# A ViT tower (token convolutions, L1 attention, routed experts): x loaded a pair ahead, 59 instead of 56 shared units, new slots

**Profile.** The page is one execution under the profiler, slowest core; times in us unless marked ns, Lnnn a source line. Parts: engine busy times, 40 slices in busy tenths (PEclk is TensorE's granted clock), DMA queues, the critical chain, the costliest instruction groups (busy, mean ns, idle before and its releaser), DMA issues.

```text
span 3923.8 us, 62787 instructions
## 1 busy us (share of the span) xinstructions
PE 3487.9 (89%) x15200; PEld 1807.2 (46%) x15200; DVE 3383.7 (86%) x4758; ACT 2720.3 (69%) x4801; POOL 2610.8 (67%) x2340
## 2 busy tenths in 40 slices
PE   5898989999889989889998899898899988998886
PEld 4444444444445444445444454444454444544433
DVE  4988889888888888888888888888888888988995
ACT  1677667767767767677676677676776776776774
POOL 2777666766666676667666666766677666667774
PEclk8989989999999999999998999999999999999998
DMA  1767666666666666666666666666667666667774
GB/s 54 148 128 140 126 125 136 129 138 128 126 137 134 131 135 127 130 130 129 137 132 123 136 133 131 137 125 130 131 132 139 131 127 134 133 131 139 139 148 85
DMA packets 192475, 508.47 MB, mean 130 GB/s; under 512 B 67990, under 2 KB 126230, under 8 KB 155448
## 3 DMA queue, kind: packets, MB, share of 16 engines
q0 software_dynamic: 73728, 469.79, 60.6%
q1 hardware_dynamic: 118712, 38.26, 4.8%
HBM read 10.79 MB, written 2.10 MB: 3 GB/s over the span
## 4 chain that ended last, share of the span: by engine, by line
PE 60%; DVE 11%; issue 10%; ACT 8%; DMA 5%; SPq 3%; POOL 1%; ACTq 1%; DVEq 0%; POOLq 0%
PE psU L367 31%; DVE S L754 7%; PE psC L380 6%; PE psZ L460 5%; DMA xin<-in_x 4%; PE psC L388 4%; PE psC L399 3%; ACT absd L559 3%; SPq L297 3%; PE psZ L437 2%; ACT kT L632 2%; PE psZ L501 2%; PE psZ L495 2%; PE psZ L454 1%; DVE S L765 1%
## 5 line engine op out<-in xcount | busy, mean ns | idle before, releaser
L754 DVE TENSOR_REDUCE S<-psU 128x16 f32<-128x1024 f32 x2304 | 2754.9, 1216 | 364.7 <-PE psU L367 343.7
L367 PE MATMUL psU<-flat,kT 99*128 99x512 bf16 x8192 | 2437.9, 404 | 247.4 <-DVE S L754 159.3
L559 ACT ACTIVATE absd<-psU 128x1024 f32<-128x1024 f32 x1792 | 1833.1, 1023 | 691.4 <-PE psU L367 678.1
L992 POOL TENSOR_TENSOR absd<-absd 128x1024 f32<-128x1024 f32 (+4 forms) x1024 | 1742.1, 1701 | 185.7 <-DMA absd<-absd 144.9
L367 PEld LDWEIGHTS psU<-flat,kT 99*128 99x128 bf16 x8192 | 743.3, 102 | 1348.7 <-DVE S L754 558.1
L976 POOL DMA_DIRECT2D absd<-absd x512 | 452.3, 883 | 632.1 <-ACT absd L559 593.5
L380 PE MATMUL psC<-c1in,w 128*128 128x256 f32 (+1 forms) x960 | 352.7, 456 | 20.1 <-DVE c1in L795 20.1
L399 PEld LDWEIGHTS psC<-c3in,w 128*128 128x128 f32 x1280 | 245.2, 206 | 164.7 <-DVE c3in L795 56.5
L399 PE MATMUL psC<-c3in,w 128*128 128x128 f32 x1280 | 274.2, 302 | 49.4 <-DVE c3in L795 49.4
L765 DVE TENSOR_REDUCE S<-absd 128x64 f32<-128x512 f32 (+2 forms) x512 | 311.3, 608 | 7.3 <-POOL absd L992 7.3
L460 PE MATMUL psZ<-P,v 128*128 128x256 f32 x1024 | 297.6, 383 | 0.8 <-ACT P L667 0.8
(11 more groups left out here) (127 smaller groups left out, 2468.1 us busy)
## 6 DMA issues: line engine op xcount, KB each, us to landing
absd<-absd POOLq DMA_DIRECT2D x288, 1024.0 KB, 7.7
absd<-absd POOLq DMA_DIRECT2D x192, 768.0 KB, 6.6
flat<-qparts SPq DMA_DIRECT2D x3072, 8.0 KB, 3.4
absd<-absd POOLq DMA_DIRECT2D x32, 512.0 KB, 4.8
xin<-in_x SPq DMA_DIRECT2D x32, 192.0 KB, 5.5
out_h<-result SPq DMA_DIRECT2D x32, 64.0 KB, 1.7
w<-in_w SPq DMA_DIRECT2D x1, 1280.0 KB
w<-in_w SPq DMA_DIRECT2D x1, 960.0 KB, 5.3
```

Of the source, the lines that this page charges most:

```text
L367: mm = nc.tensor.matmul(psU[:, slot % PLACES, hf], kT[0:99, b, hd, hf, :], flat[0:99, half % HALVES, :, lo:lo + 32], start=True, stop=True)
L559: nc.scalar.activation(absd[:, c % GROUPS, :, u], psU[:, slot % PLACES], ACT.Abs).then_inc(a_abs, 1)
L754: nc.vector.tensor_reduce(S[:, b, hd, SB * c:SB * c + SB], psU[:, slot % PLACES].rearrange("p a s w -> p s a w"), AX.XY, ALU.add, apply_ab ...
L992: nc.gpsimd.tensor_tensor(lo, lo, hi, ALU.add).then_inc(a_tree, 1)
```

**Timings so far.**

| | before |
|---|---|
| time, median of 3 | 3925.82 us (3923.77 to 3932.99) |
| profiled execution, its own time | 3925.79 us |
| span in the profile | 3923.8 us |
| PE (matmul) busy | 3487.9 us, 89% |
| DVE busy | 3383.7 us, 86% |
| ACT busy | 2720.3 us, 69% |
| POOL busy | 2610.8 us, 67% |
| mean granted TensorE clock | 0.928 |
| queue of the accumulating DMA | 469.79 MB, 60.6% of 16 engines' span |
| queue of the other DMA | 38.26 MB, 4.8% |
| chain that ended last | PE 60%, DVE 11%, issue 10%, ACT 8%, DMA 5%, SPq 3% |

**Task.**

```python
def tok(x):                                   # [64, 128, 64, 3]
    h = layernorm(x) * g0 + b0
    h = relu(conv2d(h, conv1_w, conv1_b));  h = layernorm(h) * g0 + b0
    h = relu(conv2d(h, conv2_w, conv2_b));  h = layernorm(h) * g1 + b1
    h = relu(conv2d(h, conv3_w, conv3_b))     # 256 channels, two halves side by side
    return (layernorm(h) * g1 + b1) @ out_w + out_b  # [64, 128, 64]

def attn(x):                                  # 8 heads of 64
    q, vf, vb = split(x @ wqv.T + b);  k = x[:, :, None, :] * wk
    a = -sum_w |q[b,s,h,w] - k[b,t,h,w]| / 8
    a = softmax(concat(a, zeros row), over s)[:, :t]
    o = sum over heads of (a^T-weighted vf + a-weighted vb)
    y = o * sigmoid(1.702 * o)
    return x + y @ fanin_w.T + fanin_b

def ffn(x):                                   # 32 experts, top 1, hidden 16
    e = argmax(x @ router_w.T + router_b)
    return relu(relu(x @ W1[e] + b1[e]) @ W2[e] + b2[e])

h = tok(x)
h = h + attn(layernorm(h))
h = h + ffn(layernorm(h))
```

**Patch.** The load of x for pair i + 3 is issued in iteration i after the refill that follows slot 15, instead of that for pair i + 2 at the start of iteration i; the loop of SyncE is split accordingly. The copy of x into PSUM stands in slot 2 instead of slot 5. A memset of a spare tile that only incremented a semaphore becomes a plain increment. 59 units of a pair are shared instead of 56, and the slots of nearly all small jobs move.

```diff
-SHARED = [(0, 2, 4, 6), (0, 2, 4, 6), (1, 4, 7), (1, 3, 5), (0, 2, 4, 6), (0, 2, 4, 6), (0, 2, 4, 6), (0, 2, 4, 6),
-          (0, 2, 4, 6), (0, 2, 4, 6), (0, 4), (1, 3, 5), (0, 2, 4), (0, 2, 4, 6), (0, 3, 6), (1, 3, 5)]
+SHARED = [(0, 2, 4, 6), (0, 2, 4, 6), (0, 2, 4, 6), (0, 3, 6), (0, 2, 4, 6), (0, 2, 4, 6), (0, 2, 4, 6), (0, 2, 4, 6),
+          (0, 2, 4, 6), (0, 2, 4, 6), (3, 6), (1, 3, 5), (0, 2, 4, 6), (0, 2, 4, 6), (0, 3, 6), (0, 2, 4, 6)]
...
-KQ_AT = dict(k=0, part1=7, rest1=5, part2=20, part3=17, kTa=25, kTb=30, q=13, qpart1=13, qrest1=13, qpart2=27,
-             qpart3=34)
-AT_AT = dict(vf=0, vb=8, exp=16, exp_len=9, rden=24, scale=30, scale_len=11, turna=41, turnb=44, pv=47, pv_len=7,
-             half=52, sum=53, tanh=54, gate=57)
+KQ_AT = dict(k=1, part1=11, rest1=12, part2=15, part3=13, kTa=25, kTb=30, q=13, qpart1=12, qrest1=13, qpart2=23,
+             qpart3=22)
+AT_AT = dict(vf=0, vb=8, exp=17, exp_len=12, rden=28, scale=31, scale_len=11, turna=42, turnb=44, pv=47, pv_len=7,
+             half=52, sum=53, tanh=56, gate=58)
 SECOND = 66
-EX_AT = dict(fan=60, h2=60, rstd=56, x=68, turn=70, route=76, pick=75, turnoh=81, hida=84, hidb=86, out=89, back=99)
-NORM_AT = dict(stat=0, rstd=11, x=18, turn=27, hx=73)
-HAND_AT = dict(xT=9, hx=60)
-TOK_AT = dict(copy=5, a=9, conv1=20, len1=22, b=44, conv2=54, len2=11, c=68, conv3=78, len3=29, d=108, turn=120,
-              out=124, root=0, gap=7)
+EX_AT = dict(fan=59, h2=60, rstd=57, x=64, turn=69, route=75, pick=75, turnoh=80, hida=82, hidb=86, out=89, back=101)
+NORM_AT = dict(stat=0, rstd=5, x=15, turn=28, hx=73)
+HAND_AT = dict(xT=10, hx=67)
+TOK_AT = dict(copy=2, a=10, conv1=20, len1=22, b=43, conv2=54, len2=11, c=65, conv3=78, len3=31, d=109, turn=121,
+              out=125, root=2, gap=7)
...
             def prologue():
                 load_x(1)
+                load_x(2)
...
-            def iteration(i, late=True, tokens=True, ahead=True):
-                if tokens:
-                    load_x(i + 2)
+            def iteration(i, late=True, more=True, ahead=True):
                 for j in range(4 * CHUNKS):
                     half = j + HALVES
                     if half < 4 * CHUNKS or ahead:
                         sp.wait_ge(made, SLOTS * i + 4 * (j + 1))
                         load_flat(half // (2 * CHUNKS) % 2, half % (2 * CHUNKS))
+                    if j == 3 and more:
+                        load_x(i + 3)
                     if j == 27 and late:
                         store(i - 1)
...
-            program(sp, prologue, iteration, epilogue)
+            prologue()
+            iteration(0, late=False)
+            with sp.Fori(1, PAIRS - 3) as i:
+                iteration(i)
+            iteration(PAIRS - 3, more=False)
+            iteration(PAIRS - 2, more=False)
+            iteration(PAIRS - 1, more=False, ahead=False)
+            epilogue()
...
                 dve.wait_ge(sm, after("stat1"))
-                nc.vector.memset(spare[:, :], 0.0).then_inc(sm, 1)
+                dve.sem_inc(sm, 1)
```

More of the change, by code:

```diff
@@ L171, in vit_tower @@
         one = sb("one", [T, 1])
-        spare = sb("spare", [T, 1])
         xin = sb("xin", [T, 2, 3 * J])
```

**Estimate beforehand.** The prediction saw PE, DVE, ACT and POOL all without much slack, so short stalls of an emptying engine reach PE. Gains of 55 + 20 + 3 = 78 us off 3925.8 gave 3848 us, range 3785 to 3905.

**After the run.** Change in run time: -3.6%.

| | before | changed |
|---|---|---|
| time, median of 3 | 3925.82 us | 3785.73 us (3775.15 to 3788.81) |
| ratio | 1 | 0.9635 (0.9611 to 0.9658) |
| PE, DVE, ACT, POOL busy | 89%, 86%, 69%, 67% | 90%, 87%, 74%, 72% |
| mean granted TensorE clock | 0.928 | 0.950 |

The account below looks back on a forecast made before the run.

Parts of the forecast that it names:

- The sum of three gains: Whole kernel: 55 us for x, 20 us for the shared units and 3 us for the memsets, 78 us in all.
- its small term for the units: Three more units per pair go from DVE to ScalarE; PE waits less for DVE, 20 us gained.
- the term for x, 55 us: Pair's start: copy waits for x in 29 of 32 pairs; loading a pair ahead gains 49 to 61 us.
- The new slots, set at zero: Moved slots of the small jobs in a pair: counted as zero gain, with a wide error.
- The memsets, set at 3 us: Six memsets of 0.06 us per pair: 12 us of DVE time, about 3 us on the path.
- The other side that the prediction weighed: ScalarE's jobs between evictions PE needs: 96 us more waiting against 55 us gained, ending at 3967 us; chance of slower 0.08.

**Why the prediction had the sign and missed the size.**

The prediction said 3848 us, 78 us less, within 3785 to 3905. Measured are 140 us less by the medians, 3785.73 us, at the very bottom of the range; by the ratio, 0.9635 (0.9611 to 0.9658), the middle is 3783 us, just out of it. The sum of three gains was right in direction and 62 us short, and its small term for the units hides a gain and a loss of some 90 us each. One step after another, the runs give 110 us for x, 39 for the new slots, 1 for the units, and nothing measurable for the increments.

**The main cause is the stall of ScalarE for x, and it cost 110 us.** With the load alone moved a pair ahead, the kernel took 3814.34 us, ratio 0.972 (0.9703 to 0.9736). With nothing but the copy's slot moved from 5 to 8, the load as late as before, it took 3834.1 us, 92 us less: the copy's wait of 75.8 us had become 2.1 us. So the place was right, and what had to go was the wait, not the load's place in the queue.

**The step that failed: the term for x, 55 us, from the idle time alone.** The prediction took 1.7 to 2.1 us of idle PE and DVE a pair for the whole loss. That size was right for the idle time and wrong for the whole. The slots 8 to 15 behind the stall shrank by 4.5 us a pair (10.77 to 6.28). Idle PE gives 1.8 us of it (2.35 to 0.55). The rest is TensorE's clock, which the prediction left out: behind the hole the granted clock was at the lower level, 1.2 instead of 2.4 GHz, for 5.9 us of these slots in the mean, and PE was busy there for 8.42 us, against 5.73 us for the same matmuls in the kernel without the stall. The mean clocks of the whole span have the same sign: 0.928 is 2 x (1 - 0.928) x 3924 = 565 us at the lower level, 0.959 with the load moved is 2 x (1 - 0.959) x 3811 = 312 us. Not all of it cost time: slots 16 to 31 had 7.0 us a pair at the lower level before and 3.3 us after the load was moved, and took 17.1 and 17.2 us. The trace before had the sign of it: a granted clock of 0.75 in the very stretch behind the stall, 2001.6 to 2012.1 us.

The Trainium skill, "TensorE: Matmul & The Clock Gate", section "HAM oscillation — how this bites in real kernels", reckons the loss of throttled time as that time x (1 - 1.2/2.4), half of it. By that rule 5.9 us cost an estimated 2.9 us. The trace agrees in slots 8 to 15, where 4.5 us less 1.8 us of idle leaves 2.7 us. In slots 16 to 31 it does not: 3.7 us more at the lower level, by that rule an estimated 1.9 us, cost nothing there.

**The new slots, set at zero, gave 39 us** (3814.34 to 3775.32 us at 56 units, both with the load moved), most of it in slots 72 to 87, which went from 17.7 to 15.7 us a pair. There the time at the lower clock, 4.6 us a pair, fell to none, and PE's busy time from 15.8 to 14.0 us. Which of the moved jobs did that was not tried. The prediction set this term at nothing without a reason, with only a wide error beside it.

**The three more shared units, set at 20 us, gave nothing, because they made ScalarE's loop too long.** With the load moved and the new slots, 59 units instead of 56 changed 3775.32 us into 3774.15 us; in the old slots they cost 77 us. The reasoning was right as far as it went: where PE waited for DVE, the slots 16 to 31 and 104 to 127, a pair got 3.7 us shorter, and PE's waits for DVE there fell from 3.8 to 1.6 us. But ScalarE's loop grew from 270 to 276 instructions (16 accumulator reads a turn not counted), and from then on ScalarE stood 3.65 us behind the loop's branch at each turn instead of 0.22 us, with 161 instead of 19 packets in an instruction queue. The first 16 slots of a pair took 16.1 instead of 12.2 us, again by the lower clock for the most part: it held for 8.2 us of them instead of none, PE was busy 3.3 us longer and idle 0.6 us longer. With the changed kernel's loop cut to 266 instructions, by taking out waits that were already met and no work, the kernel with 59 units took 3683.05 us, ratio 0.9387 (0.937 to 0.9405): the gap was 0.24 us, the queue 19 packets, and some 97 us (0.0248 of 3926) were given back. So in the measured change some 90 us of gain from the units (0.9615 to 0.9387, the increments among it) were lost again to the refetch. The loss also needed the place of the last unit: with the last row of shared units put back, 58 in all, the gap was 3.88 us and yet the kernel took 3728.69 us, 51 to 57 us less than the changed one.

The Trainium skill, "Runtime: NRT & Kernel Launch", section "Instruction fetch mechanics", says that a taken branch whose target is not in the engine's present window of code forces a DMA fetch before it goes on. This trace agrees, with 3.65 us for the gap. That page of the Trainium skill gives most engines room for 512 instructions, in blocks of 256. By that figure alone all these loops would fit. Measured here, there was no refetch with 266 and 270 instructions and one at each turn with 274, 276 and 278, in loops that begin at slightly different places of the program. Whether length or place decides was not separated.

**The memsets, set at 3 us, gave nothing measured**: with memsets 0.9603 (0.9579 to 0.9628), with increments 0.9635 (0.9611 to 0.9658).

**The other side that the prediction weighed, slower because ScalarE's jobs and units collide, came half true.** It named ScalarE as the engine that PE would come to wait for, and PE's waits for it rose (69.9 to 109.8 us by the matmuls, 241.2 to 344.1 us by the weight loads). The units' own time was not the cause: with them all in place and the loop short, the kernel is the fastest of all that ran. Even with the units in the old slots, where they cost most, the moved load kept the time 28 us under that of before by the ratio, 0.9928 (0.9902 to 0.9954).

What stays open: what exactly lets the clock fall (in the changed kernel it was low within slots 0 to 15 in 24 of 27 pairs, not in all), and why a kernel with 56 units and a loop made longer by met waits lost only 24 us with the same gap of 3.66 us, about 9 of them (0.29 us in each of 29 turns) in the slots behind the gap. That its last unit of a pair stands a slot earlier and the clock stayed high is what the trace shows; that this is the reason was not tried by itself, though the kernel with the last row put back points the same way.

**What to carry to other kernels.**

Price a stall by the stretch behind it, not by its idle time: where the granted clock is below 1 behind the hole, the matmuls there run at the lower clock, and where PE is what the others wait for, that time comes back too when the hole closes (2.7 us a pair here, beside 1.8 us of idle time). When a change adds instructions to an engine's loop, look at the instruction queues on the page and at the gap behind the loop's branch, since a "wait" put down to an engine that had long been done can be a fetch of code. Waits that other waits already cover are not free when they make a loop long enough to be fetched again; taking out the ten instructions was worth 100 us here.

**What the runs showed of the hardware.**

A loop of ScalarE of 276 instructions stood 3.65 us at each turn behind its branch, one of 266 stood 0.24 us; 142 packets more went through an instruction queue in 29 turns. The hole of one engine, 2.34 us of ScalarE, which left PE idle for no more than 1.67 us at once in the pair shown, was followed by 6.8 us at the lower TensorE clock (2006.9 to 2013.7 us of the trace before), and by 13.7 us in 23 of 27 pairs, in which no single idle time of PE within 8 us before the fall was over 2.9 us.
